# Low parts of the expert weights on VectorE alone, and pad rows over three queues

### What does this kernel compute?

```python
# x, ctx: (16, 128, 256); 16 heads of 8; 16 experts, top 4, hidden 176
x = x + xattn(layernorm(x), ctx, ctx)
x = x + ffn(layernorm(x))

# ffn:
scores = sigmoid(einsum('ed,btd->bte', gate_w, x)) + gate_b
weights, indices = top_k(scores, 4)
weights = weights / weights.sum(-1, keepdims=True)
shared_out = silu(x @ w1_shared) * (x @ w3_shared) @ w2_shared
h1 = einsum('btd,edc->btec', x, w1_routed)
h2 = einsum('btd,edc->btec', x, w3_routed)
experts_out = einsum('btec,ecd->bted', silu(h1 * h2), w2_routed)
routed_out = einsum('bted,bte->btd', experts_out, router_probs)
return shared_out + routed_out
```

### Which lines change?

GpSimd makes no low parts any more. VectorE makes all: of `w13` seven in the last but one step of the pipeline (where it made four), five in the last step (as before), and four behind the plan (where it made one); of `w2` sixteen behind those (where it made eight). The pad rows, which were issued by SP (eight) and ScalarE (eight), are issued by SP (seven), ScalarE (five) and GpSimd (four, behind its last scatter). The semaphores follow.

```diff
-W13_DVE = 10
+PAD_SP, PAD_ACT, PAD_POOL = range(0, 7), range(7, 12), range(12, 16)
+W13_EARLY = {0: (0, 1), 1: (1, 2), 2: (2, 3), 3: (3, 5), 5: (5, 6), 7: (6, 7)}
+W13_MID = 12
...
-        def pad(eng, experts):
+        def pad(eng, experts, stored):
...
-                eng.dma_start(xs[bass.ds(begin, P), :], padrow[:]).then_inc(pad_stored, 16)
+                eng.dma_start(xs[bass.ds(begin, P), :], padrow[:]).then_inc(stored, 16)
...
-            pad(sp, range(0, E // 2))
+            pad(sp, PAD_SP, pad_stored)
             for i in range(2):
                 sp.wait_ge(xs_stored[i], 64 * (B // 2))
-            sp.wait_ge(pad_stored, 16 * E)
+            sp.wait_ge(pad_stored, 16 * (E - len(PAD_POOL)))
+            sp.wait_ge(pad_stored_p, 16 * len(PAD_POOL))
             sp.wait_ge(plan_done, 1)
... (GpSimd)
-            def split_w13(e):
-                pool.wait_ge(w13_high, e + 1)
-                pool.tensor_tensor(w13_lo[:, :, e, :], w13_lo[:, :, e, :].bitcast(F32), w13_hi[:, :, e, :].bitcast(F32), ALU.subtract)\
-                    .then_inc(w13_split_p, 1)
-
...
-                if t == B + 2:
-                    for e in range(W13_DVE, W13_DVE + 2):
-                        split_w13(e)
-
-            for e in range(W13_DVE + 2, E):
-                split_w13(e)
-
-            for e in range(E // 2):
-                pool.wait_ge(w2_high, e + 1)
-                pool.tensor_tensor(w2_lo[:, :, e, :], w2_lo[:, :, e, :].bitcast(F32), w2_hi[:, :, e, :].bitcast(F32), ALU.subtract)\
-                    .then_inc(w2_split_p, 1)
+
+            pad(pool, PAD_POOL, pad_stored_p)
... (ScalarE)
-            pad(act, range(E // 2, E))
+            pad(act, PAD_ACT, pad_stored)
... (TensorE)
-                    pe.wait_ge(w13_split, W13_DVE)
-                    pe.wait_ge(w13_split_p, E - W13_DVE)
+                    pe.wait_ge(w13_split, E)
...
-                    pe.wait_ge(w2_split, E // 2)
-                    pe.wait_ge(w2_split_p, E // 2)
+                    pe.wait_ge(w2_split, E)
... (VectorE)
-                    if t == B + 2 and p in (0, 2, 3, 7):
-                        split_w13((0, 2, 3, 7).index(p))
+                    if t == B + 2 and p in W13_EARLY:
+                        for e in range(*W13_EARLY[p]):
+                            split_w13(e)
                     if t == B + 3 and p == 0:
-                        for e in range(4, W13_DVE - 1):
+                        for e in range(W13_EARLY[7][1], W13_MID):
                             split_w13(e)
...
             take_shared(B - 1)
-            split_w13(W13_DVE - 1)
-
-            for e in range(E // 2, E):
+            for e in range(W13_MID, E):
+                split_w13(e)
+
+            for e in range(E):
                 dve.wait_ge(w2_high, e + 1)
                 dve.tensor_tensor(w2_lo[:, :, e, :], w2_lo[:, :, e, :].bitcast(F32), w2_hi[:, :, e, :].bitcast(F32), ALU.subtract)\
                     .then_inc(w2_split, 1)
```

More of the change, by code:

```diff
@@ L193, in build @@
         w13_split = sem("w13_split")
-        w13_split_p = sem("w13_split_p")
         w2_high = sem("w2_high")
         w2_split = sem("w2_split")
-        w2_split_p = sem("w2_split_p")
         x_loaded = [sem(f"x_loaded{i}") for i in range(CSLOTS)]
@@ L255, in build @@
         pad_stored = sem("pad_stored")
+        pad_stored_p = sem("pad_stored_p")
         xt_loaded = [sem(f"xt_loaded{i}") for i in range(TS)]
```

### Where does the old version spend its time?

The page is one execution under the profiler, slowest core; times in us unless marked ns, Lnnn a source line. Parts: engine busy times, 40 slices in busy tenths (PEclk is TensorE's granted clock), DMA queues, the critical chain, the costliest instruction groups (busy, mean ns, idle before and its releaser), DMA issues.

```text
span 671.3 us, 14160 instructions
## 1 busy us (share of the span) xinstructions
PE 540.6 (81%) x3618; PEld 391.5 (58%) x3618; DVE 482.3 (72%) x1312; ACT 343.5 (51%) x898; POOL 291.3 (43%) x309
## 2 busy tenths in 40 slices
PE   3158899999999999999989995207999999999600
PEld 2024566656566666666656653006999999899600
DVE  5057566787587788877877437996888888888577
ACT  1111366565466665656655678404666666666300
POOL 6543222455446564456420445680444444444400
PEclk9666699999699999999998996557999999999955
DMA  5144343454445444545351116333444444432097
GB/s 141 47 121 141 108 124 105 121 137 120 124 120 138 123 134 117 141 120 138 113 141 43 37 52 278 103 71 88 133 130 121 116 124 114 118 114 82 10 363 263
DMA packets 70645, 82.81 MB, mean 123 GB/s; under 512 B 19411, under 2 KB 62298, under 8 KB 70451
## 3 DMA queue, kind: packets, MB, share of 16 engines
q1 hardware_dynamic: 60211, 61.99, 31.8%
q0 software_dynamic: 6912, 16.86, 8.4%
q10 hardware_dynamic: 3456, 3.16, 1.5%
HBM read 47.67 MB, written 36.26 MB: 125 GB/s over the span
## 4 chain that ended last, share of the span: by engine, by line
PE 34%; DMA 31%; SPq 21%; DVE 8%; issue 4%; ACT 2%; POOL 1%; DVEq 0%; POOLq 0%; ACTq 0%
DMA stage<-hl 23%; PE t_ps L874 12%; SPq L326 8%; SPq L338 7%; PE m_ps L897 7%; DMA mstage<-nmt 4%; PE s_ps L862 4%; PE o_ps L886 3%; DVE tcol L1179 2%; DMA out<-yo 2%; PE o_ps L708 2%; PE t_ps L696 2%; SPq L347 1%; PE m_ps L764 1%; SPq L312 1%
## 5 line engine op out<-in xcount | busy, mean ns | idle before, releaser
L948 DVE TENSOR_REDUCE nm<-s_ps 128x2 f32<-128x512 f32 x256 | 171.2, 682 | 75.0 <-PE s_ps L685 73.4
L523 ACT ACTIVATE pt<-t_ps 128x512 f32<-128x512 f32 x256 | 139.5, 599 | 66.1 <-PE t_ps L696 64.2
L685 PE MATMUL s_ps<-kbd,qs 96*128 96x512 f32 x256 | 109.0, 503 | 20.7 <-DMA kbd<-stage 15.6
L491 POOL DMA_INDIRECT ys<-ysb,meta x80 | 78.2, 977 | 107.0 <-DVE ysb L1218 104.7
L696 PE MATMUL t_ps<-qs,kbd 104*128 104x256 f32 x512 | 91.0, 297 | 11.2 <-ACT pt L523 6.2
L696 PEld LDWEIGHTS t_ps<-qs,kbd 104*128 104x128 f32 x512 | 78.3, 193 | 29.3 <-ACT pt L523 12.6
L708 PE MATMUL o_ps<-pt,vt 128*32 128x256 f32 x1024 | 84.0, 400 | 0.0
L874 PE MATMUL t_ps<-w_hi,xtt 128*128 x320 | 79.5, 330 | 1.3 <-DVE xtt L1196 1.3
L456 POOL DMA_INDIRECT xs<-rows,slotu x64 | 65.2, 1019 | 21.7 <-issue 17.5
L685 PEld LDWEIGHTS s_ps<-kbd,qs 96*128 96x128 f32 x256 | 47.5, 206 | 45.7 <-DMA kbd<-stage 17.5
L428 POOL TENSOR_SCALAR rstd<-mv 128x1 f32<-128x1 f32 x32 | 7.9, 248 | 144.9 <-DVE mv L991 92.1
(11 more groups left out here) (134 smaller groups left out, 1019.3 us busy)
## 6 DMA issues: line engine op xcount, KB each, us to landing
stage<-hl SPq DMA_DIRECT2D x96, 128.0 KB
xt<-xs SPq DMA_DIRECT2D x80, 128.0 KB, 2.1
yg<-ys SPq DMA_DIRECT2D x16, 512.0 KB, 5.3
qs<-stage SPq DMA_DIRECT2D x16, 384.0 KB
kbd<-stage SPq DMA_DIRECT2D x64, 96.0 KB
w_lo<-w SPq DMA_DIRECT2D x16, 352.0 KB, 9.2
w_lo<-w SPq DMA_DIRECT2D x1, 4096.0 KB, 13.2
x_all<-x SPq DMA_DIRECT2D x16, 128.0 KB, 2.1
```

The lines of the kernel that those rows point to most:

```text
L491: pool.indirect_dma_start(ys, bass.IndirectOffsetOnAxis(ap=meta[:, i % LT, 1:2].bitcast(U32), axis=0), ysb[:, i % TS, :], None, bounds_che ...
L523: act.activation(pt[:, pair % 2, 2 * hh:2 * hh + 2, :].rearrange("p j n -> p (j n)"), t_ps[hh][:, :], ACT.Exp, scale=SCALE).then_inc(exp_d ...
L685: mm = pe.matmul(s_ps[hh][:, :], qs[0:QK, b % QSLOTS, g, c * P:(c + 1) * P], kbd[0:QK, b % QSLOTS, g, 2 * hh:2 * hh + 2, :].rearrange("p j ...
L948: dve.tensor_reduce(nm[:, b % 2, at:at + HG * NC + 1:HG * NC], s_ps[hh][:, :].rearrange("p (j n) -> p j n", j=2), AX.X, ALU.max, negate=Tr ...
```

### How fast was the old version?

| what | value |
|---|---|
| median of 3 executions | 673.29 us (672.05 to 674.45) |
| the profiled execution, and its span | 673.33 us, 671.3 us |
| busy share of PE, DVE, ACT, POOL | 81%, 72%, 51%, 43% |
| 420 to 440 us: busy PE, DVE, ACT, POOL | 3.51, 18.36, 7.52, 14.95 us; granted clock 0.50 |
| 440 to 450 us: busy PE, DVE, ACT, POOL | 0.00, 10.00, 0.00, 10.00 us; granted clock 0.50 |
| GpSimd's copy of rows (line 449) | 0.83 us, at 424.55 us |
| ScalarE's last high part of w2; its last pad row issued | 432.2 us; 439.5 us |
| first tile row load issued; first expert product | 452.44 us; 458.15 us |

### What did the forecast say?

VectorE was taken to bound the stretch from the last batch's attention to the first expert tile. The sum -19.6 + 2.5 + 4.9 + 0.8 = -11.4 us, from 673.29 us, gave 661.8 us, range 659.3 to 665.5 us.

### Did it help?

The edit saved 1.0% of the run time.

The changed kernel took 664.27 us (662.22 to 667.7, 4 runs) against 672.67 us (667.47 to 674.45, 4 runs) for the kernel before; the ratio is 0.9895, with a 95% interval of 0.9858 to 0.9933. It is faster, by 8.4 us by the medians and 7.1 us by the ratio, where 11.4 us were forecast. Set on the 673.29 us from which the forecast of 661.8 us was taken, the ratio gives 666.2 us, just above the 665.5 us at which the forecast's range ends. Measured once more, beside 13 runs of the kernel before, it took 660.18 us against 670.94 us, ratio 0.9835 (0.9769 to 0.9902).

A forecast was written before the change was run, and what follows sets the result against it.

The forecast's parts named there:

- the term of 0.8 us for three more subtractions ahead of the plan: Before the plan: one of three added VectorE subtractions, between a normalisation's halves, delays the chain 0.8 us; the others cost nothing.
- the stages before and after keep their times: Outside the stretch from the last batch's attention to the first expert tile, the kernel's times stay unchanged.
- the steps on the pad rows: Before the tile loads: moving pads is no gain by itself; the first tile is ready 2 to 3 us before VectorE.
- The main cause: Last batch's routing and plan: VectorE stands still during GpSimd's fourteen subtractions; moving them takes 19.6 us off the chain.
- the pads are no gain by themselves: Pad rows before the tile loads: spreading them over three queues brings no gain alone; eight took 8.54 us on one queue.
- The first stall: A 128x16 tensor_scalar of 4.21 us covers two GpSimd subtractions; 3.30 us go, the row copy's 0.83 us stays.
- From there to the first tile's low part: Plan and after: 16.3 us of GpSimd's subtractions leave the chain; VectorE's added w13 cost 2.5 us and w2 4.9 us.
- The slack of the pads: Pads land about 439 us, a tile is ready near 443.5, VectorE free about 446: 2 to 3 us slack.
- The rival: GpSimd's pad writes take some 4 us each, loads start at 452 us, 673 us or more; no separate chance given.

### Why was the prediction right in its cause and too large in its size?

The forecast took 11.4 us off the kernel; the ratio gave 7.1 us. Two steps of its sum failed: the term of 0.8 us for three more subtractions ahead of the plan, which measured 2.1 us, and the step that the stages before and after keep their times, which in the first profiled execution grew by 3.7 and 0.6 us. The second did not come again: in another profiled execution attention ended at 401.34 us, against 401.58 us before. Beside the sum, the steps on the pad rows failed in both their parts: moved alone they gained 8.0 us, and their slack was at most 1.1 us in place of 2 to 3.

**The main cause, as forecast, is VectorE's standing still while GpSimd subtracts.** The forecast read a tensor_tensor on a 128x1 tile of 16.51 us, and a tensor_scalar on 128x16 of 4.21 us, as waits for GpSimd's subtractions, and expected 3.3 and 16.3 us off the chain. With GpSimd's fourteen subtractions moved to VectorE the first operation took 0.16 us and the second 1.43 us. With the low parts moved alone, and the pads on their two old queues, the kernel took 660.67 us against 672.3 us, ratio 0.9832. The engines exclude each other in both directions: where eight of the changed kernel's sixteen w2 subtractions were given back to GpSimd, they took 16.55 in place of 9.79 us and ended just 9.8 us behind VectorE's last.

The Trainium skill says under SBUF — State Buffer, "Who interferes with whom", that a VectorE instruction with two SBUF inputs contends with a GpSimd instruction that reads SBUF. The trace agrees: the plan's tensor_tensor, with two such inputs, took 16.51 us beside GpSimd's subtractions and 0.16 us without them. Under "Terms" the same page of the Trainium skill has the shared ports held for the full instruction, while the loser blocks. Here VectorE's one operation stood through twelve of GpSimd's, 16.3 us, and the measurement decides.

**What cost the time was the plan behind the stall, more than the stall itself.** The forecast priced the two engines' work one behind the other. That is the price only where VectorE is the one that stands. In the kernel before with one wait more, which holds GpSimd's last twelve subtractions until the plan is written, the same operations on the same engines took 664.77 us against 670.94 us, ratio 0.9913 (0.9876 to 0.9951): now GpSimd stood 5.7 us, and only 2.0 us of TensorE's waiting came of it. The passage from attention's end to the steady tiles (the third tile's first product) was 8.8 us shorter.

**That the pads are no gain by themselves was wrong.** Moved alone, with GpSimd's four ahead of its subtractions, they gave 664.28 us against 672.3 us, ratio 0.9891 (0.9836 to 0.9947). The delay explains it without the third queue: GpSimd's train began after the plan, and the plan's last operation fell to 0.16 us. One wait that gave the same delay, with the pads on two queues, gained as much (6.2 us). The two halves of the change heal the same stall, so their gains do not add up. Beside the moved subtractions the third queue is worth nothing that the times show: 660.67 us without it, 664.27 and 660.18 us with it.

**The sum was too large, by 1.6 us in the passage.** From attention's end to the steady tiles 11.4 us were to be saved; 9.9 and 9.8 us were, in the two profiled executions of the changed kernel. Term by term, on the first of them:
- The three more subtractions ahead of the plan were put at 0.8 us. The gate's tensor_scalar of the last batch began 21.7 us after attention's end in place of 19.6, so 2.1 us. Leaving out the three gave 1.6 us back. A subtraction begins beside GpSimd's row copy and takes 1.60 in place of 0.83 us, and the second half of the normalisation, behind it, comes 1.4 us later: the same exclusion, which the forecast did not carry over to this place. But part of the 2.1 us is TensorE's granted clock. With the early subtractions as before, the stretch took 20.3 us where only a wait was added and 21.7 us where only the pads were moved, and in both the clock fell sooner than in the kernel before (its two levels are 1.00 and 0.50; from 4 to 6 us after attention's end it averaged 0.71 in place of 0.88 in the one, from 2 to 4 us 0.66 in place of 1.00 in the other). So what the three cost stays open between these readings; that this term was short by 1.3 us is measured.
- The first stall was to lose 3.3 us and lost 2.8 us. The operation took 1.43 us, of which the row copy covers 0.84 us; it began 0.55 us before a scatter of GpSimd's ended. Where it began 0.1 us before a scatter ended, with the three subtractions left out, it took 0.96 us. Other small operations ran beside scatters in 0.2 to 0.3 us, so why this one stood is not shown.
- From there to the first tile's low part, 8.9 us were forecast (16.3 less 2.5 and 4.9) and 9.15 us measured (32.09 before, 22.94 after). This term held.

Together: 2.1 - 2.8 - 9.15 = -9.85 us. In the first profiled execution 3.7 us of the gain went again to attention, whose code is the same, and 0.6 us to the part behind the passage, so its span was 5.6 us shorter.

**The slack of the pads was thinner than 2 to 3 us.** The forecast had SP's last pad issued about 436 us and the last pad landed about 439 us, some 37 us after attention's end. It landed at 446.95 us in the first profiled execution, 41.7 us after attention's end, and the first tile was ready 0.3 us before VectorE was; in the second it was 1.1 us. The step that failed was to price the pads by their issue. Seven took 8.46 us on SP's queue where eight had taken 8.54 us, and the last needed 4.84 us more to land. The trace of the kernel before already had landings of 4.2 us in the median on SP's queue and 3.7 us on ScalarE's. These are stretches of the changed kernel (us; busy time of PE, PEld, DVE, ACT, POOL with counts; granted clock; DMA share; GB/s):

```profile
434.00:436.00 2.00, 0.00 (x0) 0.00 (x0) 1.76 (x8) 1.18 (x3) 1.65 (x2) 0.50 0.74 252
436.00:438.00 2.00, 0.37 (x1) 0.08 (x1) 1.26 (x8) 0.00 (x0) 1.74 (x3) 0.50 0.95 284
438.00:440.00 2.00, 0.00 (x0) 0.00 (x0) 2.00 (x4) 0.00 (x0) 1.46 (x3) 0.50 1.05 223
440.00:442.00 2.00, 0.00 (x0) 0.00 (x0) 2.00 (x4) 0.00 (x0) 0.00 (x0) 0.50 1.09 192
442.00:444.00 2.00, 0.00 (x0) 0.00 (x0) 2.00 (x4) 0.00 (x0) 0.00 (x0) 0.50 1.08 289
444.00:446.00 2.00, 0.00 (x0) 0.00 (x0) 2.00 (x5) 0.00 (x0) 0.00 (x0) 0.50 0.42 79
```

The DMA share stands near or above 1 for some 8 us. The last scatters and sixteen pads of 129 KB are about 2.6 MB, by an estimate 9 to 14 us at the 190 to 290 GB/s of these lines. A third queue would not shorten that: with the low parts moved and the pads on two queues, the first tile's load was issued 43.6 us after attention's end, against 42.6 us here. That the engines' rate sets the landing is read from the traces; a variant with fewer pads was not run, since its tiles would read rows that nothing wrote.

**The rival did not come.** It had GpSimd's pads take 4 us each beside VectorE's subtractions, for 673 us. They were issued in 0.54 to 0.60 us each; only their landing was slow, 6.0 us in the median.

**The whole kernel's time scatters by more than the missed terms.** The changed kernel took 664.27 us beside 672.67 and, again, 660.18 beside 670.94; its single times run from 658.08 to 667.7 us. In the first profiled execution attention ended at 405.24 us, in the second at 401.34 us, with the same code; the passage was 51.9 and 51.95 us. The 7.1 us of the first ratio and the 11.1 us of the second are best read as the same change of about 9.8 us; why attention ends earlier or later in an execution stays open.

### What carries over to other kernels?

An operation on a tiny tile that takes many microseconds, and ends with the other engine's last instruction, is a wait and not work; look for what it excludes and for what stands behind it. Before work is taken off GpSimd, try to order it: one wait that let the plan pass first brought 6.2 us where the whole change brought 10.8 us beside the same runs. A bulk of small stores is better priced by the rate at which the DMA engines move it, about 190 to 290 GB/s here, not by the issue time divided by queues, and once a stall is gone it is the next bound, within a microsecond or two here.

### What did the runs show that I had not expected?

- The exclusion lasts for a whole run of large operations. VectorE's one operation stood through twelve of GpSimd's (16.51 us), and GpSimd's train through nine of VectorE's (5.7 us). In the three variants where VectorE came with a run of large subtractions it kept its pace (eight in 4.89 us) and GpSimd stood; where it came with a single operation it stood, be it small or, beside the row copy, one large subtraction that took 1.60 in place of 0.83 us. The order of the starts as the trace shows them does not tell who wins: before, VectorE's operation began at 434.11 us, 0.2 us ahead of GpSimd's train, and lost; with one wait ahead of it, GpSimd's train began 0.2 us ahead of VectorE's subtractions, and lost. What decides stays open.
- GpSimd's scatters took 1.3 to 1.67 us in place of 0.96 us while VectorE subtracted, and VectorE's five subtractions beside them kept their 4.09 us.
- Pads issued by GpSimd landed after 6.0 us in the median, those of SP after 4.8 us and of ScalarE after 4.3 us, in the same stretch of the changed kernel.
